# Two heads in the row halves of TensorE's array, and another order of a step's products

### What does this kernel compute?

```python
def _L0_attn_ref(x, W_exp, b_exp, W_comp, b_comp):
    qkv = jnp.einsum('bsd,de->bse', x, W_exp) + b_exp
    q, k, v = jnp.split(qkv, 3, axis=-1)
    q, k, v = (split_heads(q), split_heads(k), split_heads(v))
    scores = jnp.einsum('bhqd,bhkd->bhqk', q, k) * jax.lax.rsqrt(jnp.float32(hd))
    scores = scores * mask - 10000000000.0 * (1.0 - mask)
    attn = jax.nn.softmax(scores, axis=-1)
    ctx = jnp.einsum('bhqk,bhkd->bhqd', attn, v)
    ...
x = x + _L0_attn_ref(_layernorm(x, axis=-1), W_exp, b_exp, W_comp, b_comp)
x = x + _L0_ffn_ref(_layernorm(x, axis=-1), w_gate, w_up, w_down)   # silu(gate) * up, 768 hidden
```

### Which lines change?

q and k of a unit lie in one tile now. Each head has its own 48 rows (three terms of 16) and two rows for the maximum; the even head of a pair has them from row 0 on, the odd head from row 64 on. The ones for the maximum come from one memset of k over all rows, and the zeros in q are gone. The ring's events come in groups of two heads, which fill two ring banks in immediate succession; the first of the two waits until both banks are free. The masked groups of t = 0 and 1 put heads e and e + 2 into one bank. A step on TensorE is: the scores of both pairs, one group of the ring, the product with v, the remaining groups.

```diff
+HALF = P // 2
+ROWS = 3 * HD
 ROWSM = ROWS + 2
+TERMS = ((0, 0), (0, 1), (1, 0))
-QK_LOADS, V_LOADS = 9 * 16, 16
+QK_LOADS, V_LOADS = 12 * 16, 16
...
-        self.q = sbuf(nc, ctx, f"q_sb{b}", [P, UH, S], F32R)
-        self.k = sbuf(nc, ctx, f"k_sb{b}", [P, PAIRS, S], F32R)
+        self.qk = sbuf(nc, ctx, f"qk_sb{b}", [P, 2, PAIRS, S], F32R)
...
+    def q(self, h, rows, toks):
+        at = HALF * (h % 2)
+        return self.qk[at:at + rows, 0, h // 2, toks]
...
+        for r, term in enumerate(TERMS):
+            for x, part in enumerate(term):
+                rows = qk_scratch[part, bass.ds(x * D + g * (UH * HD), UH * HD), toks].rearrange(
+                    "(pair e r) t -> e r pair t", e=2, r=HD)
+                for e in range(2):
+                    row = HALF * e + HD * r
+                    sp.dma_start(self.qk[row:row + HD, x, :, here].bitcast(F32), rows[e]).then_inc(self.loaded[c], 16)
...
-            pool.memset(ops[1].q[0:ROWS].bitcast(F32), 0.0).then_inc(q_zero, 1)
-            pool.wait_ge(q_zero, 1)
-            pool.memset(ops[1].k[ROWS:ROWSM].bitcast(F32), 1.0).then_inc(k_ones, 1)
+            pool.memset(ops[1].qk[:, 1].bitcast(F32), 1.0).then_inc(k_ones, 1)
...
-            events += [("scores", c, t, (h,), x) for h in range(UH) for x in range(c)]
-
-            n = {0: UH, 1: 2 if c else 1}.get(t, 1)
-            events += [("scores", c, t, tuple(range(h, h + n)), c) for h in range(0, UH, n)]
+            groups += [[("scores", c, t, (h + e,), x) for e in range(2)] for x in range(c) for h in range(0, UH, 2)]
+            if c and t < 2:
+                groups.append([("scores", c, t, (e, e + 2), c) for e in range(2)])
+            else:
+                groups += [[("scores", c, t, (h + e,), c) for e in range(2)] for h in range(0, UH, 2)]
...
-                if not (isinstance(start, int) and start < RING):
-                    pe.wait_ge(ring_free, start - (RING - 1))
+                if not (isinstance(start, int) and start + ahead < RING):
+                    pe.wait_ge(ring_free, start + (ahead + 1 - RING))
...
-                        mm = pe.matmul(bank[:, e * n:(e + 1) * n], q[0:ROWS, h, q_at:q_at + P],
-                                       keys[0:ROWS, h // 2, x * CH:x * CH + n], start=(e == 0), stop=True,
+                        mm = pe.matmul(bank[:, e * n:(e + 1) * n], ops[b].q(h, ROWS, slice(q_at, q_at + P)),
+                                       ops[b].k(h, ROWS, slice(x * CH, x * CH + n)), start=(e == 0), stop=True,
...
-                    mm = pe.matmul(score_ps[pair][:, e, lo:CH], ops[b].k[0:ROWSM, pair, jj * P:(jj + 1) * P],
-                                   ops[b].q[0:ROWSM, 2 * pair + e, c * CH + lo:(c + 1) * CH], start=True, stop=True)
+                    mm = pe.matmul(score_ps[pair][:, e, lo:CH], ops[b].k(2 * pair + e, ROWSM, slice(jj * P, (jj + 1) * P)),
+                                   ops[b].q(2 * pair + e, ROWSM, slice(c * CH + lo, (c + 1) * CH)), start=True, stop=True)
...
                     scores(s, b, c, jj, 0)
+                    scores(s, b, c, jj, 1)
                     fills(now[0:1])
-                    scores(s, b, c, jj, 1)
-                    fills(now[1:3])
                     if len(pending) > LAG:
                         weigh(*pending.pop(0))
-                    fills(now[3:])
+                    fills(now[1:])
```

More of the change, by code:

```diff
@@ L53 @@
 PAIRS = UH // 2
-PAIR = 2 * HD
-ROWS = 3 * PAIR
+HALF = P // 2
+ROWS = 3 * HD
 ROWSM = ROWS + 2
+TERMS = ((0, 0), (0, 1), (1, 0))
 VW = 32
@@ L96, in __init__, with k, max_rows @@
         self.v_loaded = [ctx.enter_context(nc.semaphore(f"v_loaded{b}_{c}")) for c in range(QC)]
+    def q(self, h, rows, toks):
+        at = HALF * (h % 2)
+        return self.qk[at:at + rows, 0, h // 2, toks]
+    def k(self, h, rows, toks):
+        at = HALF * (h % 2)
+        return self.qk[at:at + rows, 1, h // 2, toks]
+    def max_rows(self, h, toks):
+        at = HALF * (h % 2) + ROWS
+        return self.qk[at:at + 2, 0, h // 2, toks]
     def load(self, sp, qk_scratch, v_scratch, g, c):
@@ L139, in project @@
         xT_lo = sbuf(nc, ctx, "xT_lo", [P, 2, KD, CH], F32R)
-        qk_now = [unit1.q[:, 2 * b:2 * b + 2, :].rearrange("p x (m t) -> p x m t", m=QKT) for b in range(2)]
+        qk_now = [unit1.qk[:, b].rearrange("p x (m t) -> p x m t", m=QKT) for b in range(2)]
         qk_hi, qk_lo = [[qk_now[b][:, part] for b in range(2)] for part in range(2)]
@@ L156, in project @@
         mask_zero, mask_made, rounded = sem("mask_zero"), sem("mask_made"), sem("rounded")
-        q_zero, k_ones, v_zero, v_ones = sem("q_zero0"), sem("k_ones0"), sem("v_zero0"), sem("v_ones0")
+        k_ones, v_zero, v_ones = sem("k_ones0"), sem("v_zero0"), sem("v_ones0")
         block = ctx.enter_context(nc.Block())
@@ L197, in _ @@
                 sp.wait_ge(v_stored[b], QC // 2 * 16 + FREE)
-            sp.wait_ge(q_zero, UH)
             sp.wait_ge(k_ones, 1)
@@ L226, in _ @@
             pool.wait_ge(mask_made, 1)
[L228 to L231, removed]
+            inverse_deviation(0)
+            pool.memset(unit0.qk[:, 1].bitcast(F32), 1.0).then_inc(k_ones, 1)
+            inverse_deviation(1)
+            pool.memset(unit0.v[:], 0.0).then_inc(v_zero, 1)
             inverse_deviation(2)
[L233 to L237, removed]
             pool.wait_ge(v_zero, 1)
@@ L369, in maxima_events @@
     for c in range(QC):
-        events = []
+        groups = []
         for t in range(CT):
-            events += [("scores", c, t, (h,), x) for h in range(UH) for x in range(c)]
-            n = {0: UH, 1: 2 if c else 1}.get(t, 1)
-            events += [("scores", c, t, tuple(range(h, h + n)), c) for h in range(0, UH, n)]
-        at = [len(events) * i // (CT * (c + 1)) for i in range(CT * (c + 1) + 1)]
-        steps += [events[lo:hi] for lo, hi in zip(at, at[1:])]
+            groups += [[("scores", c, t, (h + e,), x) for e in range(2)] for x in range(c) for h in range(0, UH, 2)]
[3 more added lines that the diff above has]
+                groups += [[("scores", c, t, (h + e,), c) for e in range(2)] for h in range(0, UH, 2)]
+        at = [len(groups) * i // (CT * (c + 1)) for i in range(CT * (c + 1) + 1)]
+        steps += [groups[lo:hi] for lo, hi in zip(at, at[1:])]
     return steps
@@ L388, in ring_events @@
         u, a = divmod(i + LEAD, JU)
-        now = [] if last and u else [(u, e) for e in maxima[a]]
+        now = [] if last and u else [[(u, e) for e in group] for group in maxima[a]]
         for c in range(QC):
@@ L392, in ring_events @@
             if a == end % JU and not (last and u - end // JU > 0):
-                now.append((u - end // JU, ("max_rows", c)))
+                now.append([(u - end // JU, ("max_rows", c))])
             if i == start and not (first and c == 0):
-                now.append((0 if c else -1, ("ctx_rows", (c - 1) % QC)))
+                now.append([(0 if c else -1, ("ctx_rows", (c - 1) % QC))])
         steps.append(now)
@@ L402, in first_events, with in_order @@
     maxima = maxima_events()
-    return [[(0, e) for e in maxima[a]] + [(0, ("max_rows", c)) for c in range(QC) if a == STEPS_BEFORE[c + 1] + 1]
-            for a in range(LEAD)]
+    return [[[(0, e) for e in group] for group in maxima[a]]
+            + [[(0, ("max_rows", c))] for c in range(QC) if a == STEPS_BEFORE[c + 1] + 1] for a in range(LEAD)]
+def in_order(steps):
+    return [e for now in steps for group in now for e in group]
 def attend(nc, qk_scratch, v_scratch, qk_stored, v_stored, ctx_scratch, ctx_out, ctx_stored, w_gate, w_up, w_down,
@@ L438, in attend @@
         score_banks = [score_ps[q // 2][:, q % 2, :] for q in range(2 * PAIRS)]
-        q_zero, k_ones, v_zero, v_ones = sem("q_zero1"), sem("k_ones1"), sem("v_zero1"), sem("v_ones1")
+        k_ones, v_zero, v_ones = sem("k_ones1"), sem("v_zero1"), sem("v_ones1")
         w_in = [sem(f"w_in{i}") for i in range(3)]
@@ L449, in attend @@
         prologue = first_events()
[L450 to L453, removed]
+        before_steps = len(in_order(prologue))
+        step_len = len(in_order(ring_events(False, False)))
+        last_events = len(in_order(ring_events(False, True)))
+        assert step_len % RING == 0 and len(in_order(ring_events(True, False))) == step_len - 1
         NDIAG = CT * PAIRS
@@ L472, in in_step @@
         def in_step(unit, event, s, first=False, last=False):
-            return ring_start(s) + ([e for now in ring_events(first, last) for e in now].index((unit, event)) + 1)
+            return ring_start(s) + (in_order(ring_events(first, last)).index((unit, event)) + 1)
         def all_steps(eng, step):
@@ L491, in place_max @@
                 for h in range(UH):
-                    sp.dma_start(ops[b].q[ROWS:ROWSM, h, c * CH:(c + 1) * CH].bitcast(F32),
+                    sp.dma_start(ops[b].max_rows(h, slice(c * CH, (c + 1) * CH)).bitcast(F32),
```

(35 more changed lines are left out.)

### What did one profiled run look like?

How to read it: one execution, slowest core, us unless ns; L and a number is a source line. 1 busy time by engine, 2 the same in 40 slices (tenths; PEclk the granted TensorE clock), 3 DMA queues, 4 the chain that set the end, 5 groups by cost and what they waited for, 6 DMA issues and landing times. The chain is left out here.

```text
span 1343.1 us, 24119 instructions
## 1 busy us (share of the span) xinstructions
PE 1266.8 (94%) x7352; PEld 805.0 (60%) x7352; DVE 981.9 (73%) x2036; ACT 694.3 (52%) x882; POOL 189.6 (14%) x327
## 2 busy tenths in 40 slices
PE   3996899999999999999999999999999969999998
PEld 2884555555555555555555555555554358888887
DVE  6875988788888877888887788888784045665553
ACT  2331456656656664665665566566657723333332
POOL 4101430010010001001000100100110021211100
PEclk9996899999999997999999799999999979999999
DMA  2799133024005103300410320040000121111100
GB/s 74 284 304 281 17 60 60 6 52 72 6 9 91 32 2 61 65 6 15 93 22 3 64 61 6 21 94 16 2 9 6 42 72 47 47 47 47 47 16 32
DMA packets 134254, 76.90 MB, mean 57 GB/s; under 512 B 89600, under 2 KB 113152, under 8 KB 134144
## 3 DMA queue, kind: packets, MB, share of 16 engines
q1 hardware_dynamic: 134144, 75.53, 22.1%
HBM read 45.62 MB, written 29.36 MB: 56 GB/s over the span
## 5 line engine op out<-in xcount | busy, mean ns | idle before, releaser
L610 ACT ACTIVATE probs<-score_ps 128x1024 f32<-128x1024 f32 (+3 forms) x640 | 543.2, 894 | 344.6 <-PE score_ps L718 343.0
L640 DVE TENSOR_REDUCE part_max<-ring 128x1 f32<-128x512 f32 (+2 forms) x848 | 550.0, 686 | 102.6 <-PE ring L696 63.6
L696 PE MATMUL ring<-k_sb,q_sb 96*128 96x512 f32 (+3 forms) x1280 | 444.2, 401 | 18.8 <-PEq L123 11.9
L718 PE MATMUL score_ps<-q_sb,k_sb 98*128 98x512 f32 (+3 forms) x1280 | 380.9, 381 | 5.8 <-issue 5.5
L696 PEld LDWEIGHTS ring<-k_sb,q_sb 96*128 96x128 f32 x1280 | 240.5, 195 | 186.7 <-DVE part_max L640 99.3
L738 PE MATMUL out_ps<-probs,v_sb 128*32 128x512 f32 (+3 forms) x2560 | 302.6, 546 | 1.1 <-POOL probs L569 1.1
L718 PEld LDWEIGHTS score_ps<-q_sb,k_sb 98*128 98x128 f32 x1280 | 227.9, 193 | 120.3 <-ACT probs L610 67.5
L569 POOL TENSOR_SCALAR_AFFINE_SELECT probs<-probs 128x256 f32<-128x256 f32 x256 | 103.4, 408 | 793.5 <-ACT probs L610 790.7
L636 DVE CUSTOM_DVE_ANT_0 unread<-ring,mask 128x384 bf16<-128x384 f32 (+2 forms) x288 | 164.2, 599 | 44.0 <-PE ring L696 40.7
L738 PEld LDWEIGHTS out_ps<-probs,v_sb 128*32 128x32 f32 x2560 | 50.8, 108 | 104.0 <-issue 72.6
L959 ACT ACTIVATE silu<-g_ps 128x512 f32<-128x512 f32 x48 | 28.6, 596 | 114.0 <-PE u_ps L1094 114.0
(11 more groups left out here) (105 smaller groups left out, 1212.0 us busy)
## 6 DMA issues: line engine op xcount, KB each, us to landing
qk_scratch<-q_sb SPq DMA_DIRECT2D x32, 512.0 KB, 5.2
q_sb<-qk_scratch SPq DMA_DIRECT2D x192, 64.0 KB, 2.7
k_sb<-qk_scratch SPq DMA_DIRECT2D x96, 128.0 KB, 2.9
xt<-in_L_attn_x SPq DMA_DIRECT2D x8, 512.0 KB, 3.7
v_scratch<-v_sb SPq DMA_DIRECT2D x8, 512.0 KB, 5.9
v_sb<-v_scratch SPq DMA_DIRECT2D x32, 128.0 KB, 3.4
ctx_scratch<-ctx_out SPq DMA_DIRECT2D x32, 128.0 KB, 2.0
ctx_now<-ctx_scratch SPq DMA_DIRECT2D x8, 512.0 KB, 3.9
```

The source lines that it names most:

```text
L610: act.activation(probs[:, n % PRING, :, lo:CH], score_ps[pair][:, :, lo:CH], ACT.Exp, scale=SCALE).then_inc(probs_done, 1)
L640: dve.tensor_reduce(part_max[:, c % 2, heads[0]:heads[-1] + 1, t, x], bank[:, 0:len(heads) * n].rearrange("p (h q) -> p h q", q=n), AX.X, ...
L696: mm = pe.matmul(bank[:, e * n:(e + 1) * n], q[0:ROWS, h, q_at:q_at + P], keys[0:ROWS, h // 2, x * CH:x * CH + n], start=(e == 0), stop=Tr ...
L718: mm = pe.matmul(score_ps[pair][:, e, lo:CH], ops[b].k[0:ROWSM, pair, jj * P:(jj + 1) * P], ops[b].q[0:ROWSM, 2 * pair + e, c * CH + lo:(c ...
```

### How fast was the old version?

| | us |
|---|---|
| median of 3 runs | 1348.35 |
| lowest and highest run | 1347.86, 1356.4 |
| span of the profiled execution | 1343.1 |
| TensorE products busy in it | 1266.8 (94%) |
| VectorE busy | 981.9 (73%) |
| ScalarE busy | 694.3 (52%) |
| loop of attention within the span | about 130 to 1040 |

### What was predicted before the run?

TensorE paced the attention loop, VectorE close behind; with full overlap VectorE would become the bound. At 90% busy instead of 82% the loop's 910 us become 830, 80 less: 1270 us predicted, between 1215 and 1345.

### Did it help?

Change in run time: +2.1%.

The changed kernel takes 1378.88 us (1374.01 to 1384.89), the kernel before 1349.01 us beside it: 1.021 of the time, 95% interval 1.0162 to 1.0258, so 30 us slower.

What follows compares the result with a forecast made beforehand.

Steps and rivals of the forecast that it cites:

- The halves may run at once, and TensorE loses a good quarter of its work: Attention loop: two score products use different array halves; if pairs overlap fully, TensorE loses a good quarter of its work.
- VectorE becomes the bound and is busy 90% instead of 82%: Attention loop: VectorE sets the pace, busy 90% instead of 82%, as a pair waits for two free banks; 80 us less.
- the sum: Attention loop: 910 us x 0.82 / 0.90 = 830, 80 us less; at 96% busy 130 less.
- The strongest way to the other side: Loop: no overlap or array drains, and two-bank wait idles VectorE; 79% busy, loop 948, kernel 1386 us; slower 0.17.
- The projection and what lies ahead of the loop stay: Outside the attention loop: the projection and the part behind attention stay; other memsets and more loads lie beside the path.

### Why was the prediction wrong?

**The main cause.** The first product of a ring group waits until two of the three banks are free. With each product waiting for its own bank instead, and nothing else changed, the kernel took 1322.01 us: 57 us less than with the change as it is, and less than before. The forecast had taken this wait for a small loss. Four kernels part this wait from everything else:

| | product waits for its own bank | first product waits for both banks |
|---|---|---|
| full rows, zeros for the other head | 1349.94 us | 1376.33 us |
| half rows, two heads side by side | 1322.01 us | 1378.88 us (the change) |

The kernel before, with its old order, stands at 1348 us. The wait costs 26 us in full rows and 57 us in half rows. The new order of the step and the regrouped masked products cost nothing (1349.94 us, 1.0009 of before). The packing is worth 28 us where each product waits for its own bank, and nothing (2.5 us lost) behind the wait for both. So the wait, together with a lower clock of TensorE that came with the half rows, took all that the packing gave; the two are parted below as far as the traces allow.

**How the wait works.** VectorE needs 0.69 us for a 512-wide bank. When TensorE may start a pair, VectorE has one full bank left. A pair takes 0.50 us at the full clock, which just suffices to keep VectorE from an idle gap. Even so eight reductions then took 5.42 us, 0.68 us each, while four whose banks were full ahead of time took 2.48 us, 0.62 us each. At half the clock a pair takes 0.80 us, which does not suffice: there VectorE idled for 0.29 us, and TensorE for 0.96 us before it. TensorE runs in order, so its wait holds up the scores and the product with v behind it too.

The time from one chunk's output copy to the next tells the same without the clock. For three of a unit's four chunks all five kernels have cases at a granted clock of 1.00. Their shortest in units 2 to 7 add up to 69.9 us in full rows with the wait and 67.4 us without it, 67.0 us in half rows with the wait and 63.8 us without it; before they add up to 67.8 us. So at the full clock the wait costs some 2.5 to 3 us a unit in either layout, and takes most of the 3.6 us that the packing gives.

**What the wait alone does not explain.** By the same sums the changed kernel was not the slower one in the loop at the full clock: 67.0 us, before 67.8 us. The fourth and longest chunk never ran wholly at the full clock in it (44.9 us at 0.93, before 45.1 us at 1.00); with the same wait and one pair's scores computed twice it had a case at 1.00, 43.4 us. From 200 to 1040 us the clock stood at its lower level for about 136 us, before for 27 us, in half rows with own-bank waits still for 108 us. So the wait left little of the gain, and the 30 us by which the kernel was slower go with the lower clock, half of them ahead of the loop. That the wait costs 57 us in half rows and 26 us in full rows fits this too: at half the clock a pair takes longer than VectorE's one bank lasts. The clock's share is read from the chunks; no run held the clock.

**Step by step.**

- *The halves may run at once, and TensorE loses a good quarter of its work.* The overlap was right for the scores: a 512-wide product took 186 ns of TensorE's time, 281 ns in full rows in the same order, and 329 ns before, so part of the fall is the order's. The quarter was wrong. TensorE's busy time fell from 793 to 711 of 800 us, about a tenth, and some of that is the wait. With own-bank waits TensorE was busy for 769 us again, since the ring products then hardly overlap: 338 ns for one, 355 ns in full rows.
- *VectorE becomes the bound and is busy 90% instead of 82%.* This is the step that failed. VectorE was busy 649 of 800 us, 81%. I had seen the wait for two banks, but took it for a small loss beside the gain; with the lower clock it took the whole gain. Of the 109 us between the 1270 us of the forecast and the 1378.88 us measured the wait makes 57. The other 52 us stay without it, at 1322.01 us with VectorE busy 670 of 800 us, 84%: what remains is the quarter of TensorE's work that was not saved, and the clock, for which the sum had no term; the runs do not part these two. That a faster supplier feeds its consumer better holds only if it may run ahead, and the wait took one of three banks of that away. The Trainium skill, "TensorEngine Tiling (Array Packing)", section "PSUM Bottleneck", says that tiling speeds up TensorE but not the evacuation of PSUM, the memory of the banks. The trace agrees: a reduction takes 686 ns on average before and after.
- *The strongest way to the other side.* I named two causes together, halves that do not overlap or an array that drains between kinds of products, and the wait for two banks, at 79% and 1386 us. It came out at 81% and 1378.88 us, close to that, but the halves did overlap: the wait was right, with the lower clock in the other's place. What a drain costs no run priced.
- *The projection and what lies ahead of the loop stay.* The first exponential came 14 us later, 179.6 instead of 165.7 us. From 110 to 200 us the granted clock was 0.50, the lower of the two levels (1.2 GHz), where before it came back to 1.00 at 130 us and fell once more, from 144 to 151 us. With packing and own-bank waits it starts at 176.3 us, in full rows with own-bank waits at 167.2 us, so about 9 us of this go with the packing and not with the wait.

**What stays open.** How much the lower clock costs, and why it comes with half rows. An estimate from the chunks: in the two kernels that wait for their own bank, all four shortest chunks ran at the full clock, and packing makes them 113.1 - 105.6 = 7.5 us shorter, 60 us over 8 units, while the kernel gained 28 us; some 30 us went elsewhere, 9 of them ahead of the loop. No kernel held the clock up with half rows, so its share is argued from rows and not shown by a run.

### What carries over to other kernels?

When a producer gets faster, look first at how far it may run ahead: with three buffers, a producer that waits for two free ones leaves its consumer one buffer's time to hide a whole refill. Where two products are to run side by side in the array, compare a wait for both banks with a wait of each for its own; here the second won, though its pairs overlapped less. A change that frees an engine can be judged by the idle time in front of that engine's next wait: 57.3 us there were more telling than the 82 us by which its busy time fell.

### What did the runs show of the hardware that was not expected?

- The granted clock of the kernels with half rows stayed at 0.50 all of 110 to 200 us, whether TensorE was busy for 72.91 us of the 90 (the change) or for 84.50 us (each product waiting for its own bank), while in full rows it came back within the stretch (mean 0.80 with the wait for both banks at 73.00 us busy, 0.83 without it at 77.52 us). The lines are those of own-bank waits in half rows, then in full rows:

```profile
110.00:200.00 90.00, 84.50 (x270) 45.83 (x271) 63.03 (x149) 30.66 (x39) 19.07 (x14) 0.50 0.32 78
```

```profile
110.00:200.00 90.00, 77.52 (x354) 48.68 (x355) 74.21 (x168) 37.68 (x49) 29.05 (x23) 0.83 0.44 108
```

- In the loop of the changed kernel the clock fell again and again, 19 times from 200 to 1040 us. Before one such fall, at about 301.6 us, TensorE had waited 0.57 and 0.70 us for ring banks within two microseconds, and the next product with v took 1.93 us where it takes 1.06 at the full clock:

```profile
299.75 0.50 PE L680 MATMUL ring<-qk_sb 48*128 48x512 f32 x2 [0.57 <-DVE part_max L621]
...
301.20 0.52 PE L680 MATMUL ring<-qk_sb 48*128 48x512 f32 x2 [0.70 <-DVE part_max L621]
...
301.65 1.93 PE L722 MATMUL out_ps<-probs,v_sb 128*32 128x512 f32 x8
```

- Four reductions whose banks are full ahead of time take 2.48 us together (own-bank waits, at 310.44 us), against 0.69 us for one alone: each of the last three adds 0.60 us, so VectorE's reductions overlap by some 0.09 us where the next bank is already full.
